# A mixture-of-experts layer run twice around an attention: two DRAM sums in place of three, and the third slot group marked earlier

## The edit

There are two DRAM sums, so one fewer is zeroed, loaded and added. The last of two sums is the one that takes the last scatter. The gathers after the fourteenth are issued at a rate of four to five scatters; before, one gather went ahead of each expert's scatter until all were out. The third slot group (number 2) is marked before the loop over the experts, between the marking of the second group and the reading of its result; it is picked in round 0 and not 2 and placed in round 2 and not 4. The fourth group moves from rounds 6 and 8 to 7 and 9. The factor, computed in round 9 before, is computed in parts in rounds 4, 5, 6 and 9.

```diff
-ROWS_IN, ROWS_OUT, AHEAD = 12, 8, 10
+ROWS_IN, ROWS_OUT = 12, 8
...
-SUMS = 3
+SUMS = 2
 SUM_OF = [n % SUMS for n in range(len(SCATTERED))]
+GATHERED_AT = [min(E, ROWS_IN + 2 + (4 * n + 2) // 5) for n in range(len(SCATTERED))]
...
-            for a in range(2, SUMS):
-                zero(a)
             fetch(1)
...
-            for e in range(AHEAD):
+            for e in range(GATHERED_AT[0]):
                 gather(e)
             pool.wait_ge(acc_zeroed, 16 * SUMS)
-            for e in range(E):
-                if e + AHEAD < E:
-                    gather(e + AHEAD)
-                if e in SCATTERED:
-                    scatter(SCATTERED.index(e))
+            for n in range(len(SCATTERED)):
+                if n and GATHERED_AT[n] > GATHERED_AT[n - 1]:
+                    gather(GATHERED_AT[n] - 1)
+                scatter(n)
...
-            def weight_factor():
+            def weight_factor(part):
+                if part == 0:
...
+                    v(dve.tensor_tensor(score[:, :, :], score[:, :, :], mask16[:, :, :], ALU.mult))
+                    return
+                if part == 1:
...
+                    v(dve.tensor_reduce(chosen, score[:, :, :], AX, ALU.add))
+                    return
+                if part == 2:
+                    v(dve.tensor_reduce(zero_w, score[:, :, E:EZ], AX, ALU.add))
+                    return
...
             mark_lo(1)
+            mark_hi(2)
+            dve.wait_ge(group_ready, 3)
+            mark_lo(2)
             dve.wait_ge(iota_made, 1)
             spread_out(1)
             index(1)
...
-                if e == FACTOR_AT:
-                    weight_factor()
+                if e in FACTOR_AT:
+                    weight_factor(FACTOR_AT.index(e))
...
-PICK_AT = {2: 2, 3: 6}
-PLACE_AT = {2: 4, 3: 8}
-FACTOR_AT = 9
+PICK_AT = {2: 0, 3: 7}
+PLACE_AT = {2: 2, 3: 9}
+FACTOR_AT = (4, 5, 6, 9)
```

More of the change, by code:

```diff
@@ L253, in ffn @@
         acc_zeroed = sem("acc_zeroed")
+        last_zeroed = sem("last_zeroed")
         table_primed = sem("table_primed")
@@ L286, in fetch, with zero @@
                 sp.dma_start(wd[:, to], w["down"][es].rearrange("e p m -> p e m")).then_inc(fetched[i], 16)
-            def zero(a):
+            def zero(a, zeroed):
                 sp.dma_start(acc_dram[a].rearrange("(p t) m -> p t m", p=P),
-                             c["zeros"][:, 0:M].unsqueeze(1).to_broadcast([P, ROWS_DRAM // P, M])).then_inc(acc_zeroed, 16)
-            zero(0)
-            zero(1)
+                             c["zeros"][:, 0:M].unsqueeze(1).to_broadcast([P, ROWS_DRAM // P, M])).then_inc(zeroed, 16)
+            zero(0, acc_zeroed)
+            zero(1, acc_zeroed)
             fetch(0)
@@ L310, in _ @@
                 sp.wait_ge(gu_banked, (i - 2) * FETCH + 1)
+                if i == 2:
+                    for a in range(2, SUMS):
+                        zero(a, last_zeroed)
                 fetch(i)
@@ L342, in scatter @@
                 pool.wait_ge(y_done, e + 1)
+                if n == 2 and SUMS > 2:
+                    pool.wait_ge(last_zeroed, 16)
                 if a in SUM_OF[:n]:
@@ L662, in _ @@
             choose(3)
-            def weight_factor():
[L666 to L671, removed]
+            def weight_factor(part):
+                if part == 0:
+                    dve.wait_ge(mask_ready, 4)
+                    dve.wait_ge(score_stored, 32)
+                    v(dve.tensor_tensor(score[:, :, :], score[:, :, :], mask16[:, :, :], ALU.mult))
+                    return
+                if part == 1:
+                    v.done()
+                    v(dve.tensor_reduce(chosen, score[:, :, :], AX, ALU.add))
[3 more added lines that the diff above has]
+                    return
                 v.done()
@@ L799, in _ @@
                         add_sum(m)
-                for g in range(2, NG):
+                for g in range(3, NG):
                     if e == PICK_AT[g] - 2:
@@ L805, in _ @@
                         mark_lo(g)
+                for g in range(2, NG):
                     if e == PLACE_AT[g] - 1:
```

## The program it belongs to

```python
x = x + 0.5 * ffn(layernorm(x))
x = x + attention(layernorm(x))      # 16 heads of width 128, causal
x = x + 0.5 * ffn(layernorm(x))

# ffn: 32 experts and 32 empty ones, 8 chosen for each token, at most 128 tokens an expert
scores = softmax(x @ w_cls.T)
topk_idx = top_k(scores + bias, 8)
w = scores[topk_idx] / sum(scores[topk_idx]) * 1.5
w_r = where(topk_idx < 32, w, 0);  w_z = where(topk_idx < 32, 0, w)
buf[e] = the first 128 tokens that chose expert e
y[e]   = (silu(buf[e] @ gate[e]) * (buf[e] @ up[e])) @ down[e]
out[t] = sum over the token's experts of w_r * y  *  (1 + sum(w_z))
```

## The kernel as it stood

| what | before |
|---|---|
| time, median of 3 runs (lowest to highest) | 1658.87 us (1657.86 to 1659.2) |
| time of the profiled execution | 1656.41 us |
| its span | 1654.6 us |
| TensorE, VectorE, ScalarE, GpSimd busy, share of the span | 92%, 76%, 60%, 25% |
| first feed-forward step: first scatter starts, last scatter starts | 62.57 us, 138.68 us |
| same step: first tile added from a DRAM sum, last one ends | 146.42 us, 166.18 us |
| second step: first scatter starts, last scatter starts | 1548.12 us, 1624.05 us |
| same step: first tile added from a DRAM sum, last one ends | 1631.90 us, 1651.24 us |
| a gather on GpSimd in the loop, median | 0.99 us |
| GpSimd's gap between two such instructions | 0.30 us |
| last result of an expert ready, second step | 1611.04 us |

### One profiled run, no edit

One profiled execution on the slowest core, in us unless ns is written; L12 is line 12 of the kernel. 1 busy time (PEld: TensorE's weight loads), 2 busy tenths in 40 slices (PEclk: granted clock), 3 DMA queues, 4 the chain that ended last, 5 costly groups with the idle time before them and its releaser, 6 DMA issues. The chain is left out here.

```text
span 1654.6 us, 29208 instructions
## 1 busy us (share of the span) xinstructions
PE 1524.2 (92%) x9268; PEld 1281.0 (77%) x9268; DVE 1258.5 (76%) x2872; ACT 997.8 (60%) x2513; POOL 405.5 (25%) x339
## 2 busy tenths in 40 slices
PE   8791899999999999999989999999999999998890
PEld 5691688888887888888878888888888888876790
DVE  7555887878877878878778788787888787867554
ACT  4130767676766676767666766676767676754230
POOL 4673602020204020201130202012301011003782
PEclk9896999999999999999999999999999999998895
DMA  9887200000000000000000000000000000009788
GB/s 313 241 199 184 68 8 1 6 0 6 6 8 2 8 1 6 2 4 7 8 2 8 1 6 3 3 7 8 1 7 4 3 3 0 1 0 302 209 196 228
DMA packets 85251, 85.78 MB, mean 52 GB/s; under 512 B 8288, under 2 KB 82080, under 8 KB 85152
## 3 DMA queue, kind: packets, MB, share of 16 engines
q1 hardware_dynamic: 74016, 67.77, 12.9%
q0 software_dynamic: 11136, 16.78, 5.3%
HBM read 56.72 MB, written 27.82 MB: 51 GB/s over the span
## 5 line engine op out<-in xcount | busy, mean ns | idle before, releaser
L1319 PE MATMUL at_o<-at_pt,at_vv 128*128 128x512 f32 (+3 forms) x1920 | 496.2, 380 | 5.8 <-DVE at_pt L1467 5.3
L1292 PE MATMUL at_s<-at_kt,at_qt 128*128 128x512 f32 (+3 forms) x1920 | 479.7, 375 | 12.6 <-ACT at_prob L1194 7.7
L1201 ACT ACTIVATE at_pt<-at_t 128x512 fp32r<-128x512 f32 (+3 forms) x640 | 339.1, 537 | 232.6 <-PE at_t L1308 230.2
L1194 ACT ACTIVATE at_prob<-at_s,at_neg_max 128x512 f32<-128x512 f32 (+3 forms) x640 | 397.0, 628 | 114.2 <-DVE at_neg_max L1449 96.5
L1467 DVE TENSOR_TENSOR at_pt<-at_t,at_pt 128x512 fp32r<-128x512 f32 (+3 forms) x640 | 381.4, 605 | 106.1 <-ACT at_pt L1201 103.4
L1444 DVE TENSOR_REDUCE at_row_max<-at_s 128x1 f32<-128x512 f32 (+2 forms) x576 | 344.8, 617 | 79.7 <-PE at_s L1292 76.1
L1292 PEld LDWEIGHTS at_s<-at_kt,at_qt 128*128 128x128 f32 x1920 | 321.5, 189 | 55.2 <-ACT at_prob L1194 12.1
L1319 PEld LDWEIGHTS at_o<-at_pt,at_vv 128*128 128x128 f32 x1920 | 314.8, 190 | 52.9 <-DVE at_pt L1467 12.8
L1137 POOL TENSOR_TENSOR at_swapped<-at_swapped,at_sin 128x512 f32<-128x512 f32 x80 | 107.1, 1339 | 944.8 <-ACT at_swapped L1171 944.4
L1308 PE MATMUL at_t<-ident,at_prob 128*128 128x128 f32 x2176 | 329.1, 273 | 1.2 <-DVE at_vv L1434 1.2
L1308 PEld LDWEIGHTS at_t<-ident,at_prob 128*128 128x128 f32 x2176 | 262.2, 141 | 53.6 <-issue 1.9
(11 more groups left out here) (210 smaller groups left out, 1468.1 us busy)
## 6 DMA issues: line engine op xcount, KB each, us to landing
ffn_wgu<-in_L_ffn_w_gate_up_dram SPq DMA_DIRECT2D x16, 1024.0 KB, 6.4
ffn_acc_dram<-zeros SPq DMA_DIRECT2D x6, 2176.0 KB, 11.4
ffn_acc<-ffn_acc_dram SPq DMA_DIRECT2D x24, 512.0 KB, 8.7
ffn_wd<-in_L_ffn_w_down_dram SPq DMA_DIRECT2D x16, 512.0 KB, 9.4
ffn_row_dram<-ffn_xn SPq DMA_DIRECT2D x8, 512.0 KB, 5.6
x<-in_L_attn_x_dram SPq DMA_DIRECT2D x4, 512.0 KB, 5.9
at_wq_raw<-in_L_attn_w_aq_dram SPq DMA_DIRECT2D x16, 128.0 KB, 2.1
at_wo_raw<-in_L_attn_w_ao_dram SPq DMA_DIRECT2D x16, 128.0 KB, 2.0
```

What stands on the lines that cost most here:

```text
L1194: nc.scalar.activation(prob[(a // NB) % 2][:, a % NB, k0:k1], score_bank(a, ch)[:, 0:k1 - k0], ACT.Exp, bias=neg_max[:, a % STATS:a % STAT ...
L1201: nc.scalar.activation(pt[:, item_no(i, j) % SLOTS, 0, c0:], t_bank[bank_of(kind, (what, which))][:, c0:], ACT.Copy).then_inc(t_hi, 1)
L1292: ins = pe.matmul(out, qt[:, qi, a * P:(a + 1) * P], kt[:, ki, k0:k1], start=m == 0, stop=m == 2 and ch < i)
L1319: ins = pe.matmul(o_bank[:, c0:], vv[:, vi, j, :], pt[:, slot, pi, c0:], start=m == 0 and j == 0, stop=m == 2 and j == NB * (i + 1) - 1)
```

## A guess before measuring

The prediction took GpSimd's unbroken queue to set the end of both feed-forward steps. It summed 2 x (8.3 + 0.5 - 1.5) + 1.5 = 16.1 us saved, so 1643 us, range 1638 to 1649 us.

## Measured

Run time went up by 0.67%.

The changed kernel took 1669.02 us (median of 3, 1666.41 to 1671.21) where the kernel before took 1658.87 us. The ratio is 1.0067, 95% interval 1.0052 to 1.0082: 0.7% slower, a small change but clear of the spread between executions. The profiled execution took 1666.41 us, with a span of 1664.6 us for 1654.6. Measured again later beside the kernel before on another chip, the change came out smaller but on the same side: 1665.59 us, ratio 1.0037, interval 1.0026 to 1.0048.

What follows compares the result with a forecast made beforehand.

Steps and rivals of the forecast that it cites:

- The end of each step: End of both feed-forward steps: 16 fewer additions save 6.4 us and an earlier first load 1.9 us, 8.3 us a step.
- The way to the first scatter: Before the first scatter: early marks and round-0 pick save 0.5 us a step, a dropped zeroing 1.5 us in first step.
- The price of two sums: Between scatters: each waits for the landing of the last but one; slow landings do not fit, costing 1.5 us a step.
- The rival named in the prediction: GpSimd's scatters: most landings behind gathers take 7.5 us, 105 us for 76, about 1700 us; chance of slower 0.02.
- The tail: Last scatters of a step: landings of 3.9 us just about fit into 3.8 us between scatters two apart.
- Spreading the gathers "changes only their order": GpSimd's queue: spreading gathers changes no instruction, only their order; experts still end just ahead of their scatters; no cost counted.
- The sum for the stretch before: GpSimd's queue before the change: 28 scatters of 1.59 us, 18 gathers of 0.99 us, gaps 0.30 us, about 76 us.

## Looking back

### Why the prediction was wrong

The forecast was 1643 us, 16 us faster; the kernel became slower (1669.0 us, ratio 1.0067; 1.0037 when measured again). Point by point:

- **The end of each step: right.** The prediction saved 16 additions (6.4 us) and an earlier first load (1.9 us), 8.3 us a step. The traces show 7.7 and 7.5 us. Most of the small rest in the second step is the load of the first sum, which took 4.79 us and not 3.96 beside the last scatter.
- **The way to the first scatter: the size fits, the reasons are shown in part.** Forecast was 0.5 us a step from the early marks and 1.5 us more in the first step from the zeroing that goes. Measured from first gather to first scatter: 0.4 us less in the second step and 2.1 us less in the first. With two sums and nothing else changed, the first step gained 2.0 us too and the second nothing, which fits the zeroing. But the same way differed by 1.4 us between two executions of the changed kernel, so the fit of the small numbers may be luck. With three sums and the old order of gathers, where of the change only the early marks, the moved picks, the factor in pieces and the later zeroing of the third sum are left, the kernel took 1652.1 us for 1658.4: this part is worth more than was forecast, and where it gains is open.
- **The price of two sums: the step that failed.** The prediction held that a scatter's wait for the landing of the last but one would cost 1.5 us a step. It let landings of 3.9 us, the median, fit between, and allowed 1.5 us for all the long landings, up to 8.9 us, without working that out. The holds measured 10.0 and 12.9 us, and the stretch from first to last scatter grew by 11.0 and 13.8 us. **This is the main cause of the slower time:** GpSimd issues gathers and scatters from one queue without a pause, and with two sums a landing of 7 to 9 us beside a weight load stops it. The kernel before with two sums and nothing else had stretches of 87.8 and 87.4 us for 76, and took 1664.0 us for 1659.1. The changed kernel with three sums had 77.8 us in both steps. The changed kernel without weight loads beside the scatters (twelve experts' weights were not loaded) had 79.7 and 78.6 us, and no landing of the second step after the third scatter took over 4.0 us.
- **Why the size was missed.** The row read gave the least, the median and the greatest landing of all 28 scatters: 3.6, 3.9 and 8.9 us. The half of the scatters that has no loads beside it pulled the median down. The trace of the kernel before already had a median of 6.4 us for the first 14 scatters of the second step and 3.8 us for the last 14, and the changed kernel has the same two medians. So the landings did not get slower; they lost their room. The rival named in the prediction, most landings of 7.5 us and 1700 us in all, had the right mechanism. It counted 29 us a step, two to three times what was measured.
- **The tail: a term left out.** The prediction let landings of 3.9 us just about fit into the 3.8 us between a scatter and the next but one. A held scatter starts 0.7 us after the landing and not at once, so two of them take 4.4 us. That cost 1.7 and 1.9 us in the changed kernel, whose last six scatters have no gather between them, and about 4 us a step in the kernel before with two sums alone, where these are the last eleven.
- **Spreading the gathers "changes only their order": not quite.** Beside three sums it cost 8.6 us (1660.7 for 1652.1 us). The traces of those two kernels show 2.0 us a step more in the stretch, where GpSimd waits 2.4 us for the result of expert 7; the rest of the 8.6 us is open. The changed kernel has the same wait, and it adds about 2 us a step to the holds. Beside two sums the kernel with spread gathers (ratio 1.0037, the run again) and with the old order (1.0025) are not told apart.
- **The sum for the stretch before came out by a second error.** It took 28 scatters and 18 gathers for 76 us. From the first start to the last there are only 27 scatters, 74.3 us by the same terms; some longer instructions at the beginning (the first scatter took 2.54 us) make up the rest. The forecast doesn't hang on it.

In sum, a step saves 7.6 us at its end and pays 11 to 14 us in its stretch. The 7.1 us that are left over in the traces stand beside ratios of 1.0037 to 1.0067, which are 6 to 11 us.

The Trainium skill, "DMA: Bandwidth & Descriptors", section "Queues, rings and completion order", says that each DMA engine takes turns between the queues that have work, packet by packet. By that rule a scatter lands later when a large load is in flight, and here the traces agree in kind: 8.8 us with a weight load issued 0.4 us after it, at most 4.0 us in the second step of the kernel without such loads, after its third scatter. That the turns are the reason, and not something in DRAM, no run here shows.

### What to carry to other kernels

A min/median/max of a latency hides in which stretch the long ones fall: ask for it by window, beside the transfers that run at the same time, before a chain of dependent transfers is made shorter than the slowest of them. In a queue that issues without a pause, as GpSimd's here, a held instruction delays all behind it; three sums hid landings of 8.9 us but for 0.2 us in all, two did not. If a wait is put down to an engine whose result had long been ready, compare the start with the landing of the other thing that it waits for.

### What the runs showed of the hardware

- A GpSimd scatter held by a landing starts 0.7 to 0.8 us after it, in both steps of the changed kernel, with the old order of gathers and with two sums alone; instructions that are not held follow each other with a gap of 0.30 us.
- An adding scatter lands after 3.6 to 4.0 us with no large load beside it (25 scatters of the second step without weight loads). Beside a load of 1.5 MB of weights it took up to 8.8 us in the changed kernel.
- Code that was not changed took different times. It goes with TensorE's pace early in the two steps: in the kernel before, eight classifier matmuls of the first step took 1.00 us from 10.93 us on, in the changed kernel 1.81 us up to 16 us, and the first gather came 4.1 us later. The granted clock reads 1.00 in both, so it does not show this one. In the second step it was the other way round: from the step's start over some 15 us the granted clock was 0.68 before (1489.2 to 1505 us; 0.50, the level of 1.2 GHz, from 1494 to 1498 us) and 1.00, the level of 2.4 GHz, after (1497.8 to 1513 us), and the first gather came 4.5 us earlier. In the 19 us ahead of the step TensorE was busy 86% at a granted clock of 1.00 in both. Which way an execution goes was not found; executions of one kernel lie up to 9.5 us apart (1654.77 to 1664.27 us with three sums and spread gathers). So a single trace can mislead by some 5 us, and cutting the span at the same events shows where.
